# Recommender tower: eleven tables selected by one-hot matmuls instead of nine, in a schedule over three half-batch slots

**Trace summary.** How to read it: one execution, slowest core, us unless ns; L and a number is a source line. 1 busy time by engine, 2 the same in 40 slices (tenths; PEclk the granted TensorE clock), 3 DMA queues, 4 the chain that set the end, 5 groups by cost and what they waited for, 6 DMA issues and landing times.

```text
span 422.7 us, 14777 instructions
## 1 busy us (share of the span) xinstructions
PE 331.7 (78%) x6144; PEld 308.0 (73%) x6144; DVE 242.2 (57%) x702; ACT 179.9 (43%) x255; POOL 266.7 (63%) x279
## 2 busy tenths in 40 slices
PE   0342747589768997999799988996689968997776
PEld 0342647489658995899589967995489958996775
DVE  1234768559588793579357945792447835751221
ACT  2013445237433663366326642662136632663224
POOL 6727711777777777777777777777777577770000
PEclk9955888969967998999889999998869999999899
DMA  4553434747655454356534753466255243420220
GB/s 105 134 124 123 151 106 133 114 109 188 163 117 117 109 106 110 96 116 122 107 86 122 125 113 82 123 126 112 66 135 113 57 102 94 118 54 9 56 53 2
DMA packets 51801, 44.37 MB, mean 105 GB/s; under 512 B 31676, under 2 KB 45532, under 8 KB 51744
## 3 DMA queue, kind: packets, MB, share of 16 engines
q0 software_dynamic: 8704, 17.84, 23.3%
q1 hardware_dynamic: 43040, 25.64, 22.2%
HBM read 37.48 MB, written 5.98 MB: 103 GB/s over the span
## 4 chain that ended last, share of the span: by engine, by line
PE 62%; DMA 13%; issue 10%; SPq 7%; ACT 3%; POOL 2%; DVE 1%; POOLq 0%; ACTq 0%
PE select_ps L614 26%; PE gram_ps L645 14%; DMA stage<-in_tbl 7%; PE turn_ps L630 7%; PE mlp_ps L660 6%; SPq L222 4%; PE mlp_ps L674 4%; POOL rows_sb L335 2%; PE mlp_ps L662 2%; DMA rows_sb<-in_tbl,idx 2%; DMA stage<-in_w 2%; PE mlp_ps L682 2%; ACT xt L366 1%; DMA z_dram<-gram_sb 1%; SPq L232 1%
## 5 line engine op out<-in xcount | busy, mean ns | idle before, releaser
L335 POOL DMA_INDIRECT rows_sb<-in_tbl,idx x272 | 265.9, 978 | 113.1 <-issue 78.6
L614 PE MATMUL select_ps<-onehot,tab_hi 125*128 125x256 f32 x576 | 155.8, 304 | 45.8 <-DVE onehot L475 41.0
L475 DVE TENSOR_SCALAR onehot<-ids_sb,row_ids_f 125x256 fp32r<-125x256 int32 x576 | 176.2, 377 | 13.0 <-PE select_ps L614 8.4
L614 PEld LDWEIGHTS select_ps<-onehot,tab_hi 125*128 125x128 f32 x576 | 118.2, 205 | 48.8 <-issue 47.0
L614 PE MATMUL select_ps<-onehot,tab_lo 125*128 125x256 f32 x576 | 150.9, 296 | 0.0
L614 PEld LDWEIGHTS select_ps<-onehot,tab_lo 125*128 125x128 f32 x576 | 118.5, 206 | 0.0
L366 ACT COPY xt<-turn_ps 128x512 f32<-128x512 f32 (+1 forms) x80 | 92.1, 1174 | 46.4 <-PE turn_ps L630 46.4
L355 ACT COPY xt<-select_ps 128x256 f32<-128x256 f32 x72 | 49.5, 688 | 110.7 <-PE select_ps L614 109.9
L645 PE MATMUL gram_ps<-xt 128*27 128x27 f32 x4096 | 59.8, 202 | 36.6 <-issue 28.2
L645 PEld LDWEIGHTS gram_ps<-xt 128*27 128x27 f32 x4096 | 50.2, 113 | 49.2 <-issue 41.1
L486 DVE COPY gram_sb<-gram_ps 128x432 f32<-128x432 f32 x32 | 19.4, 606 | 85.7 <-PE gram_ps L645 85.5
(11 more groups left out here) (77 smaller groups left out, 247.1 us busy)
## 6 DMA issues: line engine op xcount, KB each, us to landing
ids_sb<-in_ids_cols SPq DMA_DIRECT2D x8, 750.0 KB
z_dram<-gram_sb SPq DMA_DIRECT2D x32, 182.2 KB
stage<-in_tbl SPq DMA_DIRECT2D x9, 500.0 KB
rows_sb<-in_tbl,idx POOLq DMA_INDIRECT x272, 3.6
ids_sb<-in_ids_cols SPq DMA_DIRECT2D x8, 375.0 KB
late<-z_dram SPq DMA_DIRECT2D x24, 104.0 KB
rows_sb<-in_dense SPq DMA_DIRECT2D x16, 64.0 KB
stage<-in_w SPq DMA_DIRECT2D x3, 234.0 KB
```

What stands on the lines that cost most here:

```text
L335: gp.indirect_dma_start(out=rows_sb[:, a, f, :], out_offset=None, in_=gathered_tables[f - 1], in_offset=bass.IndirectOffsetOnAxis(ap=idx[: ...
L475: ins = dve.tensor_scalar(onehot[:, n % PARTS, c, :], ids_sb[:, k, :], row_ids_f[:, h * VH + c:h * VH + c + 1], None, ALU.is_equal)
L614: mm = pe.matmul(select_ps[:, k % 2, 0:COLS], tab[:, k, c0:c0 + D], onehot[:, n % PARTS, c, :], start=(c0 == 0 and tab is tab_hi), stop=(c ...
```

**Timings so far.**

- time, three runs: 428.0, 424.34, 428.0 us; median 428.0 us
- span of the profiled execution (first to last instruction): 422.7 us
- TensorE matmul busy: 331.7 us (78%)
- GpSimd busy: 266.7 us (63%)
- VectorE busy: 242.2 us (57%)
- ScalarE busy: 179.9 us (43%)
- mean granted TensorE clock: 0.903
- chain that ended last, largest shares: TensorE 62%, DMA 13%, issue 10%, sync queue 7%

**Computes.**

```python
e = jnp.stack([tbl_0[ids[:, 0]], ..., tbl_25[ids[:, 25]]], axis=1)   # 2048 x 26 x 128
combined = jnp.concatenate([dense[:, None, :], e], axis=1)
interactions = jnp.einsum('bfd,bgd->bfg', combined, combined)
z = jnp.concatenate([dense, interactions[:, iu, ju]], axis=1)         # iu, ju: 351 pairs
h = jnp.concatenate([z, dense], axis=1)
h = jnp.maximum(h @ W_top1 + b_top1, 0.0)                             # 607 x 512
h = jnp.maximum(h @ W_top2 + b_top2, 0.0)                             # 512 x 256
y = h @ W_top3
```

**Patch.** The smallest eleven tables are selected: the ten of 1000 rows and one of 1250 rows (ten chunks), 90 chunks a turn instead of 72; fifteen tables are gathered. The one-hot buffer becomes a ring of 12 chunks. `xt` has three half-batch slots instead of two; the grams of a turn's second half come after the first two selections of the next turn. The network of turn i-1 runs late in turn i (layer 1) and early in turn i+1 (layer 2, result). All indices of the gathers come in one load. Tables are staged in three slots (two in the third `xt` slot, one in `gram_sb`), each loaded in two parts. Ids come in parts of two tables, two buffers. The grams are written in one DMA in place of four and read in 15 DMAs in place of three; the last turn does this for each half by itself. The result is computed in four column groups at once. Loops on the engines are unrolled, and the scratch for the gathers' descriptors goes from 8192 to 4096 bytes.

```diff
-SELECTED = 9
+SELECTED = 11
-PAIR = 2
-PARTS = 6
+SLOTS = 3
+RING = 12
+IDS_PART = 2
+SCRATCH = 4096
...
-        onehot_all = sb("onehot", [P, PARTS, VH, COLS], F32R)
+        onehot = sb("onehot", [VP, RING, COLS], F32R)
-        xt = sb("xt", [P, PAIR, P, F])
+        xt = sb("xt", [P, SLOTS, P, F])
...
+            def load_table(k):
+                if k >= STAGES:
+                    sp.wait_ge(lo_ready, k - STAGES + 1)
+                src = selected_tables[k].rearrange("(p c) d -> p (c d)", c=VC[k])
+                sp.dma_start(stage(k)[0:112, :], src[0:112, :]).then_inc(stage_in[k % STAGES], DMA)
+                sp.dma_start(stage(k)[112:VP, :], src[112:VP, :]).then_inc(stage_in[k % STAGES], DMA)
...
+            sp.dma_start(idx[:, :, :], idx_in_order).then_inc(idx_in, DMA)
...
# VectorE
+            def turn(i):
+                for k in range(2 if i else 0, NS):
+                    if i == 0:
+                        split_lo(k)
+                    make_onehot(i, k)
+                    if i and k in (2, 3):
+                        copy_gram(2 * i - 1, k - 2)
...
+                if i:
+                    split_z(i - 1)
+                copy_gram(2 * i, 0)
+                if i < LAST:
+                    make_onehot(i + 1, 0)
+                copy_gram(2 * i, 1)
+                for g in range(2):
+                    if i:
+                        split_h1(i - 1, 2 * g)
+                        split_h1(i - 1, 2 * g + 1)
+                    else:
+                        weight_lo(g)
+                    if i < LAST and g == 0:
+                        make_onehot(i + 1, 1)
...
# TensorE
+            def turn(i):
                 for k in range(NS):
+                    select(i, k)
+                    if i and k < 2:
+                        grams(2 * i - 1, k)
+                    if i >= 2 and k < 2:
+                        layer2(i - 2, k)
+                    if i >= 2 and k == 2:
+                        result(i - 2)
+                    if k in (3, 5, 7, 9):
+                        turn_rows(2 * i, (k - 3) // 2)
...
+                grams(2 * i, 0)
+                turn_rows(2 * i + 1, 0)
+                grams(2 * i, 1)
...
+                for g in range(2):
+                    if i:
+                        layer1(i - 1, 2 * g)
+                        layer1(i - 1, 2 * g + 1)
+                    turn_rows(2 * i + 1, g + 1)
+                if i == LAST:
+                    layer2(i - 1, 0)
+                turn_rows(2 * i + 1, 3)
...
-    nc = bacc.Bacc("TRN2", target_bir_lowering=False, num_devices=1, dynamic_dma_scratch_size=8192)
+    nc = bacc.Bacc("TRN2", target_bir_lowering=False, num_devices=1, dynamic_dma_scratch_size=SCRATCH)
```

More of the change, by code:

```diff
@@ L75, in build_dlrm @@
     U = C1 + C2 + 1
-    assert len(TURNED_BY) == NS and TURNED_BY[-1] < PAIR * GROUPS
-    assert D == P and B == TURNS * COLS and V == VC * VP and VC == 2 * VH and 2 * NS % PARTS == 0 and NPAIR == ZC * ZP
+    VP = 125
+    VC = [t.shape[0] // VP for t in selected_tables]
+    VAT = [sum(VC[:k]) for k in range(NS)]
+    VT = sum(VC)
+    assert D == P and B == TURNS * COLS and NPAIR == ZC * ZP and all(t.shape[0] == VP * c and c % 2 == 0 for t, c in zip(selected_tables, VC))
+    SLOT = max(VC) * D
+    STAGES = (P * F) // SLOT + 1
+    WEIGHTS = ZC + 3
+    JOBS = NS + WEIGHTS
+    PARTS = [(k, min(k + IDS_PART, NS)) for k in range(0, NS, IDS_PART)]
+    NPART = len(PARTS)
+    assert NPART in (4, 6)
     runs, at = [], 0
@@ L84, in build_dlrm, with unit, units_to_free @@
             m = min(n, ZP - at % ZP)
[L85 to L89, removed]
-            e0, n, at = e0 + m * (F + 1), n - m, at + m
-    chunk_runs = [sum(r[3] == c for r in runs) for c in range(ZC)]
+            runs.append((e0, m, at // ZP, at % ZP))
+            e0, n, at = e0 + m * (F + 1), n - m, at + m
+    chunk_runs = [sum(r[2] == c for r in runs) for c in range(ZC)]
+    SIZES = [VC[k] // 2 for k in range(NS) for h in range(2)] * TURNS
+    ENDS = [sum(SIZES[:n + 1]) for n in range(len(SIZES))]
+    def unit(i, k, h):
+        return (i * NS + k) * 2 + h
+    def units_to_free(n):
+        return sum(e - s < ENDS[n] - RING for e, s in zip(ENDS, SIZES))
     with ExitStack() as ctx:
@@ L143, in build_dlrm @@
         small_in = sem("small_in")
-        stage_in = [sem("stage_in0"), sem("stage_in1")]
+        idx_in = sem("idx_in")
+        stage_in = [sem(f"stage_in{s}") for s in range(STAGES)]
+        weight_in = [sem(f"weight_in{s}") for s in range(ZC)]
         hi_ready = sem("hi_ready")
@@ L152, in build_dlrm @@
         gram_cleared = sem("gram_cleared")
[L153 to L156, removed]
+        dense_in = [sem(f"dense_in{a}") for a in range(2)]
+        ids_in = [sem(f"ids_in{s}") for s in range(2)]
+        gathered = [[sem(f"gathered{a}_{g}") for g in range(GROUPS)] for a in range(2)]
         onehot_ready = sem("onehot_ready")
@@ L165, in build_dlrm @@
         z_in = [sem(f"z_in{c}") for c in range(ZC)]
+        half_out = [sem(f"half_out{a}") for a in range(2)]
+        half_in = [[sem(f"half_in{a}_{c}") for c in range(ZC)] for a in range(2)]
         z_split = sem("z_split")
-        x_copied = sem("x_copied")
         x_split = sem("x_split")
@@ L184, in by_unit @@
+        out_turn = out.rearrange("(i a j q) o -> i j a (q o)", a=2, j=NJ, q=QUAD)
+        out_last = out.rearrange("(i t n) o -> i t (n o)", t=NJ, n=QT)
+        x_turn = [v.rearrange("d (j a q) -> d a j q", j=NJ, a=2) for v in (x_hi, x_lo)]
+        x_last = [v.rearrange("d (a j q) -> d a j q", j=NJ, a=2) for v in (x_hi, x_lo)]
         def by_unit(ap, c):
             return ap.rearrange("d (p c) -> d c p", c=c)
-        staged = [(selected_tables[k].rearrange("(p c) d -> p (c d)", c=VC), VP, VC * D,
-                   tab_hi[:, k, :], tab_lo[:, k, :], None) for k in range(NS)]
@@ L189, in build_dlrm @@
[L189 to L200, removed]
@@ L210, in build_dlrm @@
+        split_of = [(by_unit(weight_stage(c, ZP), C1), w1z_hi[:, c, :, :], w1z_lo[:, c, :, :]) for c in range(ZC)]
+        split_of += [(by_unit(weight_stage(0, P), C1), w1x_hi[:, :, :], w1x_lo[:, :, :])]
+        split_of += [(weight_stage(s, P).rearrange("d (k p c) -> d k c p", k=2, c=C2),
+                      w2_hi[:, k:k + 2, :, :], w2_lo[:, k:k + 2, :, :]) for s, k in ((2, 0), (0, 2))]
+        assert len(split_of) == WEIGHTS and C1 == 4 and C1 * N2 == 2 * UNIT and N1 == UNIT
         last_banks = [select_ps[:, 0, :], select_ps[:, 1, :], turn_ps[:, 0, :], turn_ps[:, 1, :]]
@@ L277, in ahead @@
-            def ahead(i):
-                load_ids(i, 0, False)
-                load_rows(i, 0, False)
-                load_ids(i, 1, False)
-                load_rows(i, 1, False)
-            load_rows(0, 0, True)
-            load_staged(0)
-            load_ids(0, 0, True)
-            load_staged(1)
-            load_ids(0, 1, True)
-            load_rows(0, 1, True)
-            for k in range(2, NS):
-                load_staged(k)
-            load_ids(1, 0, False)
-            load_rows(1, 0, False)
@@ L293, in _, with load_dense, load_ids @@
-            for k in range(NS, NS + 2):
-                load_staged(k)
+            def load_dense(h):
+                if h >= 2:
+                    sp.wait_ge(turned, (h - 2) * GROUPS + 1)
+                sp.dma_start(rows_sb[:, h % 2, 0, :], dense[h * P:(h + 1) * P, :]).then_inc(dense_in[h % 2], DMA)
+            def load_ids(i, n):
+                k0, k1 = PARTS[n]
+                if i or n >= 2:
+                    pi, pn = (i, n - 2) if n >= 2 else (i - 1, NPART - 2 + n)
+                    sp.wait_ge(onehot_ready, unit(pi, PARTS[pn][1], 0))
+                sp.dma_start(ids_sb[:, n % 2, 0:k1 - k0, :],
+                             ids_cols[i:i + 1, k0:k1, :].to_broadcast([P, k1 - k0, COLS])).then_inc(ids_in[n % 2], DMA)
@@ new lines, in store_y @@
+            def store_y(i):
+                if i < LAST:
+                    sp.wait_ge(mlp_copied, (i + 1) * U)
+                    for j in range(NJ):
+                        sp.dma_start(out_turn[i, j], y_sb[j * QUAD:j * QUAD + 1, :].rearrange("o (a q) -> o a q", a=2)
+                                     ).then_inc(y_out, DMA)
+                else:
+                    sp.wait_ge(last_copied, U)
+                    for j in range(NJ):
+                        sp.dma_start(out_last[i, j:j + 1], y_sb[j * QUAD:j * QUAD + 1, :]).then_inc(y_out, DMA)
@@ L295, in _ @@
+            sp.dma_start(idx[:, :, :], idx_in_order).then_inc(idx_in, DMA)
+            load_table(0)
+            load_ids(0, 0)
+            load_table(1)
+            load_dense(0)
+            load_ids(0, 1)
+            load_table(2)
+            load_table(3)
+            load_dense(1)
+            for k in range(4, NS):
+                if k % IDS_PART == 0:
+                    load_ids(0, k // IDS_PART)
+                load_table(k)
```

(222 more changed lines are left out.)

541 lines of the change are left out of this document (199 added, 342 removed).

**After the run.** Slower: a run takes 7.3% more time than it did.

The change made the kernel slower: 456.8 us (median of 4 runs, 455.14 to 461.71) against 428.0 us; the ratio is 1.073, 95% interval 1.063 to 1.083. The profiled execution took 456.85 us, with a span of 455.1 us against 422.7 us.

A forecast was written before the change was run, and what follows sets the result against it. The prediction took TensorE alone to bound the middle, with the gain at the start: 110 + 6 x 43.5 + 4 + 27, about 402 us of span, 407 us as timed, range 385 to 428.

The forecast's parts named there:

- TensorE alone then sets the pace: about 43 us a turn: Middle: with four gathers fewer and 36 selection matmuls more a turn, TensorE alone was to bound a turn at about 43 us.
- if the grams, now put between selections, lose their gaps: Middle: condition for the turn of about 43 us, that TensorE's grams between selections run without idle gaps.
- the 43.5 of the forecast's sum: Middle: time per turn used in the sum, six turns of 43.5 us each.
- GpSimd and TensorE were said to share the pace: Middle of the kernel before: gathers about 43 us a turn on GpSimd, TensorE busy about 40 us of a turn.
- 42.5 us for a turn of the kernel before: Middle of the kernel before: the same table's selection returns after 42.5 us, from 219.42 to 261.89.
- The start was to give back about 20 us: Before the third turn: three staging buffers, split loads and a single index load were to save about 20 us.
- The end was to stay: Tail: 27 us from 395.65 on were to stay, since the round trip through DRAM stays.
- The 5 us added from span to time: Whole kernel: a span of about 402 us was taken to give 407 us as timed.
- The stated way to the other side: Selections: VectorE, only 12 one-hots ahead, makes TensorE wait; 47 us a turn, about 430 us; chance of slower 0.14.

**Why the prediction was wrong.**

The forecast was 407 us, faster; measured were 456.8 us, slower by 7.3%. **The main cause is late ids.** VectorE makes its one-hots from ids that come through two small buffers, and the loads stand behind other work on the sync queue. From the second turn on VectorE runs out of ids in each turn, and TensorE out of one-hots. In the fifth turn TensorE idled 3.6 us and, 1.5 us after its restart, ran 3.4 us at 1.2 GHz instead of 2.4. With all id loads kept but issued most of a turn ahead, the kernel took 423.4 us instead of 456.8. That run left out the low parts of two tables to make room, with as many matmuls; the run that used the same room for a longer ring and kept the ids late took 453.2 us, so the room itself is not the gain.

The Trainium skill, "TensorE: Matmul & The Clock Gate", section "HAM oscillation — how this bites in real kernels", describes a kernel that waits for a DMA in each step and starts each next step at half clock. The trace agrees in the main: the granted clock falls to 0.51 behind the wait for ids, though only after 1.5 us at 1.00, and it stays at 1.00 in the five turns measured without the wait. Against the kernel before the half clock is no loss: over five turns the mean granted clock was 0.94 before and 0.97 after.

Point by point:

- "TensorE alone then sets the pace: about 43 us a turn". This is the step that failed. TensorE's own work was sized well: 40.0 us busy a turn before, 44.2 after, 43.4 with ids ahead and the clock at 1.00. But a turn took 51.2 us, because 7.0 us of idle time came with it. With ids ahead a turn took 46.85 us, 3.45 of it idle. So late ids cost 3.5 us of idle time a turn, and 0.85 us of busy time, which goes with the half clock. The forecast added up each engine's work, gave the wait for ids no term, and did not ask when each load can be issued: in the new kernel's sync queue the id loads stand behind the write that waits for the grams, a dense load that waits for TensorE, and the stores that wait for results.
- "... about 43 us a turn if the grams, now put between selections, lose their gaps." They lost them only in part: a turn idled 4.6 us before and, with ids on time, still idles 3.45 us. At 46.85 us a turn is 3.4 us above the 43.5 of the forecast's sum, 20 us in six turns, which is more than the 16 us between 423 and 407.
- GpSimd and TensorE were said to share the pace, so that freeing GpSimd gains nothing in the middle. GpSimd hardly shared it: the kernel before with four gathers a turn left out took 422.2 us beside 426.5 us. The gathers ran back to back and looked like a limit, but 1% hung on them. The forecast also took 42.5 us for a turn of the kernel before; five turns of it average 44.5, since one took 51.3 us (261.89 to 313.16, granted clock 0.87).
- The start was to give back about 20 us. It gave 9: the third turn's first selection came at 120.48 us instead of 129.62. Most of the rest was lost to late ids too: VectorE waited 7.0 us for them in the second turn, and with ids ahead the third turn's second selection came 7.3 us earlier still.
- The end was to stay, and it did: from the eighth turn's second selection to the end, less one mean turn, are 22.1 us before and 21.3 after. The 5 us added from span to time were 1.75 (455.1 and 456.85 us).
- The stated way to the other side was VectorE's one-hots behind a ring of 12, with 47 us a turn and 430 us. That cost is real, and smaller than that of the ids: a ring of 20 gave 3.7 us with late ids, and 9.8 us when ids were loaded only once (419.8 to 410.0), where a turn fell from 46.75 to 44.98 us. So the 47 us a turn came close for ids on time, but the ring's share in it is under 2 us.

Why did taking work away not help? The wait for ids does not follow the amount of work. With 36 selection matmuls a turn left out the time fell by 4.5 us, with the 18 one-hots left out as well by 6.7 us, although 0.12 us a matmul makes 34.6 us in all. The load goes out only after the dense load and the stores, and lands 3.5 us later. VectorE's wait for ids stays (32.3 us in all, 30.7 and 30.9 in these two runs), TensorE idles longer (8.5 us a turn instead of 7.0), and its clock falls further: 0.97 over five turns of the changed kernel, 0.93 and 0.94 in these. And why did moving the loads up in the queue give only 8 us? Because the last table's ids then stood behind fifteen small reads, and VectorE waited there, 18.0 us in all.

The change therefore holds a gain of about 1% (interval 0.1 to 2.2%), and with a longer ring perhaps 4% (410.0 us with ids loaded only once, which is not the whole computation). A kernel with both, and nothing left out, was not tried; whether the room is there is open.

**What to carry to other kernels.**

When a change turns one large buffer into a few small ones that are refilled, list for each refill what stands before it in its in-order queue, and compare the moment of issue plus the landing time with the moment of use; busy totals don't show this. A run that takes work away and gains nothing suggests that a latency sets the pace: then take away the suspected wait whole, since a wait that is moved looks like one that did not matter. And count a TensorE gap with the half-clock stretch behind it.

**What the runs showed of the hardware.**

Small DMAs cost the queue that issues them: fifteen reads of at most 26 KB took 6.31 to 7.22 us of the sync queue, 0.42 to 0.48 us each, and four stores of 0.2 KB took 2.43 us, 0.6 each, while one write of 864 KB took 0.33 us. The fifteen took about twice the 3.5 us in which a load of 256 KB of ids landed. The Trainium skill, "DMA: Bandwidth & Descriptors", section "Issuing engines are not separate DMA queues", says that starting DMAs from several engines saves only the time to start them, usually small beside the DMA. Here starting the fifteen reads took longer than a whole load of ids behind them; how long one read itself took no row here shows, and whether another engine's queue would have helped was not tried.
